# Gates of the four token chunks transposed together, and the experts' bias as one f32r product with a block diagonal

### Which function is being tuned?

```python
# per sample: x2 is 512 x 128; E = 8 experts, K = 2, D = H = 128
logits = x2 @ router_w
probs = softmax(logits)
top_p, top_e = top_k(probs, K)          # the two gates of a token
for each chosen expert e:
    h = gelu(x2 @ w_in[e] + b_in[e])
    y = (h @ w_out[e] + b_out[e]) * top_p
out = sum of the two y
x = x + gb * out
```

### What was edited?

The gates and their rounded and remaining parts now stand side by side: `gate2` has, per chunk, four groups of eight columns (gate, its f32r rounding, and twice the difference), 128 columns in all. One transpose turns all four chunks. ScalarE copies the 128 columns to `gateT`, VectorE copies that again as f32r to `gateT_r`. The bias product is one f32r matmul of 512 columns against a block diagonal `bout`, built on VectorE at the start from sixteen loaded copies of the biases, in which rows of rounded and of remaining bias alternate. The row store to DRAM becomes four stores, one per chunk.

```diff
@@ -77,7 +77,14 @@
         win_hi = sb("win_hi", [P, NE, P], F32R)
         win_lo = sb("win_lo", [P, NE, P], F32R)
         wout = sb("wout", [P, NE, P])
-        bout = sb("bout", [P, P])
+        bout_ld = sb("bout_ld", [P, P])
+        bout_hi = sb("bout_hi", [P, P], F32R)
+        bout_part = sb("bout_part", [P, P])
+        bout_rows = sb("bout_rows", [P, P])
+        bout = sb("bout", [P, T, P], F32R)
+        low_row = sb("low_row", [P, 1])
+        high_row = sb("high_row", [P, 1])
+        row_chunk = sb("row_chunk", [P, T])
         c_sb = sb("c_sb", [NB, P])
         silu_c = sb("silu_c", [NB, P])
         silu_cT = sb("silu_cT", [P, NB])
@@ -151,8 +158,9 @@
         einv = sb("einv", [P, T])
         chosen = sb("chosen", [P, T, NE])
         echosen = sb("echosen", [P, T, NE])
-        gate2 = sb("gate2", [P, T, P])
-        gateT = sb("gateT", [P, 2, NTOK])
+        gate2 = sb("gate2", [P, T, 4, NE])
+        gateT = sb("gateT", [P, 2, P])
+        gateT_r = sb("gateT_r", [P, 2, P], F32R)
         gate_bc = sb("gate_bc", [P, 2, NE, NTOK])
         u = sb("u", [P, U, NTOK])
         v = sb("v", [P, U, NTOK])
@@ -168,13 +176,14 @@
         pQV_flat = pQV[:, :, :, :].rearrange("p t w c -> p (t w c)")
         pQT = pQV_flat[:, 0:NTOK]
         pS = pC[:, 0:P]
+        pGT = pB[:, P:2 * P]
         pSSQ = pB[:, T * NE:T * NE + T]
 
         s = {n: sem(n) for n in (
 
-            "x_loaded c_loaded w_loaded rows_loaded bias_loaded experts_loaded const_set const_ready silu_ready tr_silu tr_w tr_rows siluT_ready cols_ready "
+            "x_loaded c_loaded w_loaded rows_loaded bias_loaded experts_loaded bout_loaded const_set const_ready silu_ready tr_silu tr_w tr_rows siluT_ready cols_ready "
             "w_hi_ready attn_w_ready wo_gain_ready bv_ready mm_mod mm_ga prep_mod gate_steps ga_ready gates_stored gates_loaded gb_ready gb_stored gb_loaded "
-            "win_hi_ready bout_zero expert_w_ready "
+            "win_hi_ready bout_steps bout_ready expert_w_ready "
 
             "st1_done mv1_done ve1_done rstd1_ready nmr1_ready xn1_ready "
 
@@ -183,7 +192,7 @@
             "outT_ready sq_ready ssq_done veo_done rstdo_ready xg_ready wog_ready wo_done x1_ready st2_done mv2_done ve2_done rstd2_ready nmr2_ready xn2_ready "
 
             "modB_ready h2T_done h2hi_ready h2lo_ready logits_done lg_ready top_done top2_done cut_done lshift_ready elg_ready "
-            "esum_done einv_done chosen_done gate2_ready gateT_done gateT_ready "
+            "esum_done einv_done chosen_done gate_done ghi_done gate2_ready gateT_done gateT_ready gateTr_ready "
 
             "row_stored mm1_done gelu_done v_done vp_done mm2_done yg_ready out_ready stored"
         ).split() + [f"part{j}_{half}" for j in range(PARTS) for half in range(2)]}
@@ -235,8 +244,8 @@
                 sp.dma_start(rw[:, :], router_w).then_inc(s["experts_loaded"], DMA)
                 sp.dma_start(win[:, :, :], w_in.rearrange("e d h -> d e h")).then_inc(s["experts_loaded"], DMA)
                 sp.dma_start(wout[:, :, :], w_out.rearrange("e h d -> h e d")).then_inc(s["experts_loaded"], DMA)
-                sp.wait_ge(s["bout_zero"], 1)
-                sp.dma_start(bout[0:NE, :], b_out).then_inc(s["experts_loaded"], DMA)
+                for row in range(0, P, NE):
+                    sp.dma_start(bout_ld[row:row + NE, :], b_out).then_inc(s["bout_loaded"], DMA)
 
             def spread_mod_gates():
                 sp.wait_ge(s["ga_ready"], 3)
@@ -268,8 +277,9 @@
 
 
                     sp.wait_ge(s["gateT_ready"], b + 2)
-                    sp.dma_start(route_scratch[nxt], gateT[0:NE, nxt, :]).then_inc(s["row_stored"], DMA)
-                    sp.wait_ge(s["row_stored"], DMA * (b + 2))
+                    for t in range(T):
+                        sp.dma_start(route_scratch[nxt, :, t * P:(t + 1) * P], gateT[t * 4 * NE:t * 4 * NE + NE, nxt, :]).then_inc(s["row_stored"], DMA)
+                    sp.wait_ge(s["row_stored"], T * DMA * (b + 2))
                     for j in range(PARTS):
                         es = slice(j * NE // PARTS, (j + 1) * NE // PARTS)
                         sp.dma_start(gate_bc[:, nxt, es, :].rearrange("p e n -> p (e n)"),
@@ -297,7 +307,6 @@
                 pool.wait_ge(s["const_set"], 3)
                 pool.affine_select(out=bm, in_=bm, compare_op=ALU.is_ge, fill=0.0, base=HEAD_DIM - 1,
                                    pattern=[[HEAD_DIM, HEADS], [0, HEAD_DIM]], channel_multiplier=-1).then_inc(s["const_ready"], 1)
-                pool.memset(gate2[:, :, :], 0.0)
                 pool.memset(top2[:, :, :], 3.0e38).then_inc(s["const_ready"], 1)
 
             def expert_parts():
@@ -399,7 +408,7 @@
             act.activation(woT[:, :], pQT[:, 3 * P:4 * P], ACT.Copy).then_inc(s["w_hi_ready"], 1)
 
             def expert_parts():
-                act.wait_ge(s["experts_loaded"], DMA * 4)
+                act.wait_ge(s["experts_loaded"], DMA * 3)
                 act.activation(win_hi[:, :, :], win[:, :, :], ACT.Copy).then_inc(s["win_hi_ready"], 1)
 
             def h_evac(n):
@@ -458,9 +467,9 @@
 
             def gateT_evac(n, par):
                 act.wait_ge(s["gateT_done"], n + 1)
-                w(act, "row_stored", DMA * (n - 1))
-                w(act, "mm2_done", NE * (n - 2) + 1)
-                act.activation(gateT[:, par, :], pB[:, :], ACT.Copy).then_inc(s["gateT_ready"], 1)
+                w(act, "row_stored", T * DMA * (n - 1))
+                w(act, "gateTr_ready", n - 1)
+                act.activation(gateT[:, par, :], pGT, ACT.Copy).then_inc(s["gateT_ready"], 1)
 
             def gelu(b, e):
                 act.wait_ge(s["mm1_done"], NE * b + e + 1)
@@ -534,11 +543,12 @@
             pe.wait_ge(s["attn_w_ready"], 2)
 
             def router_here():
-                pe.wait_ge(s["experts_loaded"], DMA * 4)
+                pe.wait_ge(s["experts_loaded"], DMA * 3)
 
             def experts_here():
                 pe.wait_ge(s["expert_w_ready"], 1)
                 pe.wait_ge(s["gb_ready"], 1)
+                pe.wait_ge(s["bout_ready"], 1)
 
             def hT(n):
                 pe.wait_ge(s["xn1_ready"], T * (n + 1))
@@ -623,9 +633,7 @@
             def gate_turn(n):
                 pe.wait_ge(s["gate2_ready"], n + 1)
                 w(pe, "veo_done", n + 2 if not isinstance(n, int) else min(n + 2, NB))
-                for t in range(T):
-                    i = pe.transpose(pB[:, t * P:(t + 1) * P], gate2[:, t, :], ident[:, :])
-                i.then_inc(s["gateT_done"], 1)
+                pe.transpose(pGT, gate2[:, :, :, :].rearrange("p t k e -> p (t k e)"), ident[:, :]).then_inc(s["gateT_done"], 1)
 
             def hidden(b, par, e):
                 if e == 0:
@@ -638,10 +646,9 @@
 
             def combine(b, par, e):
                 if e == 0:
-                    pe.wait_ge(s["gateT_ready"], b + 1)
+                    pe.wait_ge(s["gateTr_ready"], b + 1)
                     w(pe, "yg_ready", b)
-                    for t in range(T):
-                        mm(pY[:, t * P:(t + 1) * P], gateT[:, par, t * P:(t + 1) * P], bout[:, :], start=(t == 0), stop=False, skip_group_check=True)
+                    mm(pY[:, :], gateT_r[:, par, :], bout[:, :, :].rearrange("p t c -> p (t c)"), start=True, stop=False, skip_group_check=True)
                 w(pe, *weighed(b, e))
                 for t in range(T):
                     i = mm(pY[:, t * P:(t + 1) * P], v[:, e % U, t * P:(t + 1) * P], wout[:, e, :], start=False, stop=(e == NE - 1), skip_group_check=True)
@@ -705,7 +712,6 @@
         @block.vector
         def _(dve):
 
-            dve.memset(bout[:, :], 0.0).then_inc(s["bout_zero"], 1)
             pmod = pB[:, 0:4 * NB].rearrange("p (i b) -> p i b", b=NB)
 
             def hold_gate(sign, mag, src, dst, done):
@@ -753,8 +759,27 @@
 
                 dve.wait_ge(s["const_ready"], 3)
                 dve.tensor_tensor(bv_mask[:, :], bv_mask[:, :], blockmask[:, :], ALU.mult).then_inc(s["bv_ready"], 1)
+                parity = ident[:, :].rearrange("p (a w e) -> p w a e", w=2, e=NE)
+                dve.tensor_reduce(high_row[:, :], parity[:, 0, :, :], AX.XY, ALU.add)
+                dve.tensor_reduce(low_row[:, :], parity[:, 1, :, :], AX.XY, ALU.add)
+                dve.tensor_reduce(row_chunk[:, :], ident[:, :].rearrange("p (t k) -> p t k", t=T), AX.X, ALU.add)
                 hold_gate(gsign_b[:, :], gabs_b[:, :], pY[0:NB, 2 * P:3 * P], gb_rows[:, :], "gb_ready")
                 dve.wait_ge(s["bv_ready"], 1)
+
+            def expert_parts():
+                dve.wait_ge(s["bout_loaded"], DMA * P // NE)
+                dve.tensor_copy(bout_hi[:, :], bout_ld[:, :]).then_inc(s["bout_steps"], 1)
+                dve.wait_ge(s["bout_steps"], 1)
+                dve.tensor_tensor(bout_part[:, :], bout_ld[:, :], bout_hi[:, :].bitcast(F32), ALU.subtract).then_inc(s["bout_steps"], 1)
+                dve.wait_ge(s["bout_steps"], 2)
```

(26 more changed lines are left out.)

### What did one profiled run look like?

One profiled execution on the slowest core, in us unless ns is written; L12 is line 12 of the kernel. 1 busy time (PEld: TensorE's weight loads), 2 busy tenths in 40 slices (PEclk: granted clock), 3 DMA queues, 4 the chain that ended last, 5 costly groups with the idle time before them and its releaser, 6 DMA issues.

```text
span 427.9 us, 8780 instructions
## 1 busy us (share of the span) xinstructions
PE 385.2 (90%) x2660; PEld 347.4 (81%) x2660; DVE 302.7 (71%) x1080; ACT 294.3 (69%) x518; POOL 221.0 (52%) x222
## 2 busy tenths in 40 slices
PE   4545777999999999999999999999999999999895
PEld 3445575899888888898898988888989989989885
DVE  3576474678778787878887878878787876764631
ACT  3445547685786878695959778687869596776541
POOL 3432516245564747465556556473746555565341
PEclk9968666799999999999999999999999999999999
DMA  6721005042240606061432415050605132324060
GB/s 199 271 87 38 2 27 197 1 149 100 58 167 28 221 25 222 25 190 56 124 123 70 154 40 205 26 221 25 222 25 171 53 119 106 128 98 190 36 221 27
DMA packets 17789, 47.52 MB, mean 111 GB/s; under 512 B 2068, under 2 KB 4967, under 8 KB 17511
## 3 DMA queue, kind: packets, MB, share of 16 engines
q1 hardware_dynamic: 17568, 46.84, 31.6%
q10 hardware_dynamic: 198, 0.41, 0.3%
HBM read 42.76 MB, written 4.48 MB: 110 GB/s over the span
## 4 chain that ended last, share of the span: by engine, by line
PE 52%; DVE 17%; issue 10%; ACT 7%; POOL 4%; ACTq 1%; DVEq 0%; POOLq 0%
PE pY L647 19%; PE pH L635 6%; PE pH L636 5%; PE pH L637 5%; ACT u L468 3%; ACT L468 3%; DVE top L876 3%; PE pC L587 3%; DVE yg L907 2%; DVE qs L802 2%; DVE qmax L798 2%; PE pB L627 1%; DVE qs L793 1%; PE pB L614 1%; DVE lg_cut L882 1%
## 5 line engine op out<-in xcount | busy, mean ns | idle before, releaser
L647 PEld LDWEIGHTS pY<-wout,v 128*128 128x128 f32 x1024 | 126.4, 191 | 5.7
L647 PE MATMUL pY<-wout,v 128*128 128x128 f32 x1024 | 129.4, 275 | 0.0
L468 ACT ACTIVATE u<-pH,cols 128x512 f32<-128x512 f32 x128 | 87.1, 684 | 38.2 <-PE pH L637 38.0
L338 POOL TENSOR_TENSOR v<-u,gate_bc 128x512 f32<-128x512 f32 x48 | 67.0, 1397 | 48.8 <-ACT u L468 33.8
L902 DVE TENSOR_TENSOR v<-u,gate_bc 128x512 f32<-128x512 f32 x80 | 61.1, 766 | 26.9 <-ACT u L468 13.1
L635 PE MATMUL pH<-h_hi,win_hi 128*128 128x512 f32 x128 | 60.0, 469 | 9.4 <-ACT u L468 9.4
L636 PE MATMUL pH<-h_hi,win_lo 128*128 128x512 f32 x128 | 51.2, 400 | 0.0
L637 PE MATMUL pH<-h_lo,win_hi 128*128 128x512 f32 x128 | 50.7, 396 | 0.0
L328 POOL TENSOR_TENSOR rstd_o<-ve_o,neg_half 128x4 f32<-128x4 f32 x16 | 16.3, 1016 | 57.2 <-DVE ve_o L836 57.2
L346 POOL TENSOR_TENSOR h_lo<-h,h_hi 128x512 fp32r<-128x512 f32 x16 | 21.1, 1317 | 41.2 <-ACT h_hi L409 41.2
L436 ACT ACTIVATE eq<-qs 128x512 f32<-128x512 f32 x16 | 10.1, 631 | 38.7 <-DVE qs L802 38.7
(11 more groups left out here) (144 smaller groups left out, 881.9 us busy)
## 6 DMA issues: line engine op xcount, KB each, us to landing
gate_bc<-route_scratch SPq DMA_DIRECT2D x64, 512.0 KB, 5.4
x_all<-in_L_attn_x SPq DMA_DIRECT2D x16, 256.0 KB, 6.7
out<-x_all SPq DMA_DIRECT2D x16, 256.0 KB, 2.0
gates<-gate_scratch SPq DMA_DIRECT2D x1, 2048.0 KB, 6.9
gb_bc<-gb_scratch SPq DMA_DIRECT2D x1, 1024.0 KB, 4.8
win<-in_L_ffn_w_in SPq DMA_DIRECT2D x1, 512.0 KB
wout<-in_L_ffn_w_out SPq DMA_DIRECT2D x1, 512.0 KB
wmod_sb<-in_L_wmod ACTq DMA_DIRECT2D x1, 384.0 KB, 3.5
```

The source lines that it names most:

```text
L338: pool.tensor_tensor(v[:, e % U, :], u[:, e % U, :], gate_bc[:, par, e, :], ALU.mult).then_inc(s["vp_done"], 1)
L468: act.activation(u[:, e % U, :], pH[:, e % 2, :], ACT.Gelu_apprx_tanh, bias=cols[:, e:e + 1]).then_inc(s["gelu_done"], 1)
L647: i = mm(pY[:, t * P:(t + 1) * P], v[:, e % U, t * P:(t + 1) * P], wout[:, e, :], start=False, stop=(e == NE - 1), skip_group_check=True)
```

### What were the times without the change?

| | |
|---|---|
| median of 3 runs | 424.73 us (422.46 to 429.39) |
| profiled execution | 429.81 us, its span 427.9 us |
| busy over the span | PE 385.2 us (90%), DVE 302.7 (71%), ACT 294.3 (69%), POOL 221.0 (52%) |
| 20 to 80 us | PE busy 41.2 of 60 us, granted clock 0.83, 0.59 and 0.67 in its thirds |
| 80 to 100 us | PE busy 20.00 us, granted clock 0.97 |
| 120 to 360 us | PE busy 233.1 of 240 us, granted clock 1.00 |
| 360 to 400 us | PE busy 40.00 of 40 us, DVE 26.6, ACT 26.8 |

### What was predicted before the run?

The prediction took TensorE to set the pace from about 80 us to the end. Savings of 4 us in about 12 attention steps and 4 us in four others, less 2 us, made 6 us: 418.5 us, between 412 and 425.

### What happened to the run time?

Change in run time: -1.1%.

The changed kernel took 421.54 us, median of 14 runs (418.89 to 422.24), beside 425.48 us for the kernel before on the same chip (422.29 to 429.39). The ratio is 0.9887, 95% interval 0.9861 to 0.9913: 1.1% faster, some 4.8 us.

The account below looks back on a forecast made before the run.

Parts of the forecast that it names:

- the twelve steps with attention work: Steps where TensorE waits ahead of hidden(6) for expert 4's gelu; only the transpose saving counts, 12 x 0.33 = 4 us.
- the first and the last three: Steps with TensorE busy 40 of 40 us; bias product and transpose savings both count, 4 x 0.99 = 4 us.
- 2 us of costs: Charge for start bias loads, building the block diagonal, VectorE's small operations and SyncE's row stores: 2 us in all.
- The bias product is worth nothing in the middle steps: At L644, ahead of hidden(6): its 0.66 us saving becomes more waiting for expert 4's gelu in steps with attention work.
- The transposes count in full in the middle steps: At L627, behind the wait for expert 4's gelu: 0.33 us saved in each of about 12 steps, 4 us.
- The feared case: Gate broadcast lands after experts 0 and 1 want it; each step grows 0.5 us, about 433 us; slower by over 2%: 0.05.

Follow-up runs that it names:

- the second profile of before: The kernel before, unchanged, profiled again for its start; its first step took 24.35 us, not 28.03; no total time is given.

### Why was the prediction nearly right in the total and wrong in where the time is saved?

The forecast was 418.5 us, 6 us under the 424.73 measured at the time; the kernels measured side by side gave 421.54 and 425.48, and about 4.8 us by their ratio (3.7 to 5.9 by its interval, so 6 us of gain is a little too much). It was built from 4 us in the twelve steps with attention work, 4 us in the first and the last three, in which TensorE was taken never to wait, and 2 us of costs. The total came near partly by luck. Counted over the same steps in two profiles, the twelve gave 4.5 us, but mostly by ways that were not forecast (the order in which VectorE and GpSimd meet, of which more below), and the other four 1.65 us of their 4 (-0.16, 1.00, 0.26 and 0.55).

**The main cause of the gain.** The largest part is TensorE time saved in the last four of the fifteen steps between gate stores, where attention work runs out: 80.10 us before, 77.50 after, 2.60 us less. One f32r bias product (0.24 us) for four f32 ones (0.89) and one transpose (0.11) for four (0.44) save 0.98 us of TensorE a step, but only the 14th step, in which TensorE waits for no gelu, became that much shorter (19.46 to 18.46 us). In the others the saving turned in part into a longer wait for the gelu of expert 4: from 0.50 to 1.02 us in the 12th, from none to 0.21 in the 13th, from 0.61 to 1.37 in the 15th, and they gained 0.48, 0.86 and 0.26 us. So the forecast's term for the first and the last three steps, 0.99 us in each, was sized too high: it took TensorE as never waiting there, and waits came up as its work went. The first step, which that term counted too, gained nothing (24.51 us, 24.35 before).

Edits of one part each agree in kind, but do not split the 2.60 us cleanly. Three of four transposes taken out of the kernel before made these steps 1.26 us shorter; the bias product issued four times in the changed kernel made them 1.27 us longer; the transpose issued four times in it made them 2.88 us longer, as further waits came with it. The rest of the gain is 1.43 us in the third step and 1.50 us in the eight middle steps. Most of the 1.50 is shown below to come from when VectorE and GpSimd meet; for the 1.43 that is only read from traces.

**The bias product is worth nothing in the middle steps: right.** The forecast placed the four f32 products under TensorE's wait for the gelu of expert 4. With the f32r product issued four times, which gives that TensorE time back, the middle steps kept 23.09 us, and the wait fell from 1.2 to 0.6 us a step.

**The transposes count in full in the middle steps: the step that failed.** The forecast took 0.33 us from each of twelve steps, 4 us, because the transposes lie behind that wait. Removed alone from the kernel before, they took nothing from the middle: 23.29 us a step against 23.28. The cycle that sets the step does not close over TensorE alone. The timelines of all engines in a long step of the changed kernel, from VectorE's variance to the key product (TensorE's product of the key weights with the normed input h, issued as the rounded h_hi and the rest h_lo):

```profile
247.59 0.17 DVE L885 TENSOR_SCALAR ve<-mv 128x4 f32<-128x4 f32 x1
247.93 1.53 POOL L360 TENSOR_TENSOR rstd<-ve,neg_half 128x4 f32<-128x4 f32 x1 [0.48 <-DVE ve L885]
249.49 0.16 DVE L890 SCALAR_TENSOR_TENSOR nmr<-mv,rstd 128x4 f32<-128x4 f32 x1 [0.90 <-POOL rstd L360]
249.78 1.65 ACT L437 ACTIVATE xn<-x_all,nmr,rstd 128x128 f32 x4 [0.57 <-DVE nmr L890]
251.34 0.67 ACT L477 ACTIVATE u<-pH,cols 128x512 f32<-128x512 f32 x1
251.91 0.76 ACT L417 ACTIVATE h<-pA,modA 128x512 f32<-128x512 f32 x1
252.57 0.77 ACT L418 ACTIVATE h_hi<-pA,modA 128x512 fp32r<-128x512 f32 x1
253.41 1.82 POOL L355 TENSOR_TENSOR h_lo<-h,h_hi 128x512 fp32r<-128x512 f32 x1 [2.04 <-ACT h_hi L418]
255.28 0.50 PE L562 MATMUL pA<-h_hi,wk_hi 128*128 128x512 f32 x1 [0.17 <-POOL h_lo L355]
```

VectorE waits for GpSimd's reciprocal root (rstd), ScalarE for VectorE, then works four operations without a gap up to h_hi, GpSimd's h_lo waits for that, and TensorE's key product for h_lo. In the kernel before TensorE reached that product 0.53 to 0.65 us after h_lo had ended: h_lo ended at 238.13 us, the product started at 238.78. The forecast never worked out this slack. When TensorE's side gets 0.33 us shorter, h_lo in every second step starts together with VectorE's multiply and takes 1.82 instead of 1.27 us; together, 0.88 us, they use the slack up, and the key product waits for h_lo. In the steps between, 0.30 us of slack is left and the step is 0.09 us shorter, which the longer ones (0.10) take back.

**What the middle did gain.** It gained 0.19 us a step, 1.5 us in eight steps and not the 2.6 that 0.33 would give. Most of it, 0.15 us a step, hangs on an operation that the forecast booked as a cost. VectorE's 0.2 us copy of the turned gates holds back its multiply, so that in every second step GpSimd's root starts 0.03 us earlier than the multiply and takes 1.01 instead of 1.53 us. With the copy moved behind the multiply, the root was long again in every step, the middle steps rose from 23.09 to 23.24 us, and the kernel's ratio to the one before went from 0.9887 to 0.9948.

**The third step: 24.27 or 24.28 us in all three profiles with the old gates, 22.85 to 23.41 in all five with the new ones.** The trace of the second profile of before, VectorE and GpSimd in that step:

```profile
109.88 1.68 DVE L813 TENSOR_TENSOR qn<-eq,qinv 128x512 f32<-128x512 f32 x1
...
109.74 1.28 POOL L338 TENSOR_TENSOR v<-u,gate_bc 128x512 f32<-128x512 f32 x1 [2.43 <-ACT u L468]
```

VectorE's multiply starts 0.14 us after GpSimd's and takes 1.68 us; in the changed kernel VectorE is first, at 107.59 us, and takes 0.69, while GpSimd's takes 1.64. That is a reading of the traces, no run isolated it, and what put VectorE first stays open.

The Trainium skill, "SBUF — State Buffer", section "Who interferes with whom", says that a VectorE instruction with two SBUF inputs contends with a GpSimd instruction that reads SBUF, and that issue order decides who is blocked. This trace agrees in most pairs above: GpSimd's root, started second, was stretched by 0.52 us, and VectorE's multiply, started second, by 0.99; h_lo, started within 0.01 us of the multiply, was stretched by 0.54. The section also calls the shared ports an exclusive lock. One pair does not fit a lock held for the whole time that the profile gives an instruction: VectorE's multiply at 225.07 us took its usual 0.70 while GpSimd's root, started at 225.04, ran until 226.05.

**The costs: forecast at 2 us, not shown part by part.** The forecast let sixteen bias loads delay the next loads by 7 us; they held SyncE's queue for 6.95 us, and the next load came 4.8 us later (13.81 us against 9.03, as the one load before had taken 1.93). Loading the biases once gave the same total, 421.88 us, so no cost of theirs shows, as argued. VectorE's three added operations take 0.63 us a step (0.18, 0.22 and 0.23), as estimated, and one of them gains time. The stored row's later broadcast (2.2 us from first store to broadcast, 1.47 before) was waited for in no middle step.

From the second step on, the profiles of the two kernels differ by 5.8 us (0.26 + 1.43 + 1.50 + 2.60) and by 0.55 us behind the last transposition, 6.3 in all, while the ratio of many runs gives 4.8. Some 0.5 us of the third step's gain only this profile has. The 1 us that is left may be the price of building the block diagonal (about 3 us of VectorE from 43.4 us on), or the start's own scatter. That stays open.

**The other side.** The feared case, that the gates' broadcast lands late in every step (433 us), did not come: VectorE waited for it once between 100 and 120 us, 1.7 us, and from 360 us on 5.9 us in all, where it had waited 5.4.

### What carries over to other kernels?

A saving on the busiest engine counts only up to the slack of the next loop, so before it is multiplied by the number of steps, follow that loop too: here TensorE was 97% busy, 0.33 us a step was taken out after its only long wait, and the middle steps gained nothing from it alone. Before a stretch is taken as one without waits, look at every step of it: a wait that is short or absent before can grow as work ahead of it goes, here from 0.61 to 1.37 us in one of the last steps. Where VectorE and GpSimd both run on the path, an edit of 0.2 us can change which of the two starts first, and that can be worth more than the work removed; compare mean durations of the same instruction in neighbouring steps to find it. Read step lengths from a repeating event: they showed differences of 0.1 us where whole executions scatter by some 3 us.

### What did the runs show that was not expected?

- When operations with two inputs ran at once on VectorE and GpSimd, the one that started later was mostly stretched by half a us or more: GpSimd's root from 1.01 to 1.53 us with a start 0.03 us after VectorE's, its 128x512 subtraction from 1.28 to 1.82 us with the same start, VectorE's 128x512 multiply from 0.69 to 1.68 us with a start 0.14 us after GpSimd's. One that started 0.03 us after GpSimd's root was not (0.70 us).
- TensorE's granted clock between 70 and 80 us was 0.54 in one profile of the kernel before and 1.00 in the other, with TensorE busy 8.30 and 7.35 of 10 us; the step was 28.03 and 24.35 us. The same program thus differs by 3.7 us in one step of its start.
- An f32r product of 512 columns took 0.24 us on the chain, and four f32 products of 128 columns took 0.89, for the same output.
